# A graph network with gathered rows: more tiles fetched by SyncE, a lead of twenty tiles at first, and sixteen tiles gathered from the raw input

## The diff under test

- `FORE` goes from 40 to 48. The first 16 of these tiles (`RAW`) are gathered from the input x itself, and so need not wait for `x0_table`. VectorE takes mean and variance of the gathered rows, and ScalarE norms them in place, between the evacuations of table 0.
- SyncE fetches 7 tiles of layer 0 (114 to 411) and 8 of layers 1 and 2 (64 to 411), where it was 6 in each. In layer 0 it begins at its turn 44 instead of 56, ahead of the transfer of keys at turn 48; in the later layers at turn 12 instead of 16.
- GpSimd may be 20 tiles ahead of TensorE below tile 96, then 12 as before; `SLOTS`, the ring of gathered tiles, goes from 24 to 21.
- The pause behind a gather of the first `FORE` tiles is 288 words, where it was 320.

```diff
-SLOTS = 24
+SLOTS = 21
-HEAD_PAUSE = 320
+HEAD_PAUSE = 288
-FORE = 40
+FORE = 48
+RAW = 16
+RAW_SD_AT = 6
+RAW_AT = 8
-FETCHED = (108, 166, 224, 282, 340, 398)
-FETCH_FROM = 56
-LATER_FROM = 16
+FETCHED = (64, 114, 164, 214, 264, 314, 364, 411)
+NOT_FIRST = 1
+FETCH_FROM = 44
+LATER_FROM = 12
+AHEAD_AT_FIRST = 20
+CATCHING_UP = 96
...
-    FETCH_TILES = [TILES * L + t for L in range(GIN) for t in FETCHED]
+    FETCH_TILES = [TILES * L + t for L in range(GIN) for t in FETCHED[0 if L else NOT_FIRST:]]
...
+            if t < RAW:
+                pe.wait_ge(s_raw, t + 1)
+            else:
+                pe.wait_ge(s_fore_row[t // BATCH], 16 * BATCH)
...
+        def raw_deviation(act):
+            act.wait_ge(s_raw_mv, 1)
+            nc.scalar.activation(raw_sd[:], raw_mv[:, :, 1], ACT.Sqrt, bias=vecs[:, 7:8]).then_inc(s_raw_sd, 1)
+
+        def raw_tile(act, t):
+            act.wait_ge(s_raw_nm, 1)
+            nc.scalar.activation(fore_rows[:, t, :], fore_rows[:, t, :], ACT.Relu, bias=raw_nm[:, t:t + 1],
+                                 scale=raw_rs[:, t:t + 1]).then_inc(s_raw, 1)
...
+        def raw_stats(dve):
+            for t in range(RAW):
+                if t % BATCH == 0:
+                    dve.wait_ge(s_fore_row[t // BATCH], 16 * BATCH)
+                done = nc.vector.bn_stats(raw_stat[:, t, :], fore_rows[:, t, :])
+            done.then_inc(s_raw_stat, 1)
+            dve.wait_ge(s_raw_stat, 1)
+            for t in range(RAW):
+                done = nc.vector.bn_aggr(raw_mv[:, t, :], raw_stat[:, t, :])
+            done.then_inc(s_raw_mv, 1)
+
+        def raw_norm(dve):
+            dve.wait_ge(s_raw_sd, 1)
+            nc.vector.reciprocal(raw_rs[:], raw_sd[:]).then_inc(s_raw_rs, 1)
+            dve.wait_ge(s_raw_rs, 1)
+            nc.vector.scalar_tensor_tensor(raw_nm[:], raw_mv[:, :, 0], -1.0, raw_rs[:], ALU.mult, ALU.mult
+                                           ).then_inc(s_raw_nm, 1)
...
             for t in range(FORE):
-                pool.indirect_dma_start(fore_rows[:, t, :], None, x0_table,
+                if t == RAW:
+                    pool.wait_ge(s_x0, 16 * GROUPS)
+                pool.indirect_dma_start(fore_rows[:, t, :], None, x if t < RAW else x0_table,
...
-                        if G % FREE == 0 and G >= FORE + AHEAD_OF_PE:
-                            pool.wait_ge(s_mm, (G + FREE - AHEAD_OF_PE - FORE) // FREE)
-                        if G in END_TILES or G in FETCH_TILES:
+                        ahead = AHEAD_AT_FIRST if G < CATCHING_UP else AHEAD_OF_PE
+                        if G % FREE == 0 and G >= FORE + ahead:
+                            pool.wait_ge(s_mm, (G + FREE - ahead - FORE) // FREE)
+                        if G in END_TILES + FETCH_TILES + ACT_TILES:
                             continue
...
                     evacuate(act, nc.scalar.copy, 0, b, 0)
                     evacuate(act, nc.scalar.copy, 0, b, 1)
+                    if b == RAW_SD_AT:
+                        raw_deviation(act)
+                    if RAW_AT <= b < RAW_AT + RAW:
+                        raw_tile(act, b - RAW_AT)
...
             nc.vector.tensor_tensor(key_near, key_f[:, 0:FORE], fore_at, ALU.subtract).then_inc(s_near, 1)
+            raw_stats(dve)
+            raw_norm(dve)
             dve.wait_ge(s_total, 1)
             nc.vector.tensor_scalar(flag[:, 0:1], ps_total[:, 0:1], 0.0, None, ALU.is_equal).then_inc(s_flag, 1)
```

More of the change, by code:

```diff
@@ L207, in gnn_kernel @@
     END_TILES = [TILES * L + TILES - 1 for L in range(GIN)]
-    assert 0 < ENDS <= REGS and AHEAD_OF_PE <= SLOTS
-    FETCHES = len(FETCHED)
-    FETCH_TILES = [TILES * L + t for L in range(GIN) for t in FETCHED]
-    assert HEAD < FETCH_FROM < FETCHED[0] and FETCHED[-1] < TILES - 1 and FETCHED[0] > LATE_TILES
+    assert 0 < ENDS <= REGS and AHEAD_OF_PE <= AHEAD_AT_FIRST < SLOTS
+    FETCH_TILES = [TILES * L + t for L in range(GIN) for t in FETCHED[0 if L else NOT_FIRST:]]
+    assert HEAD < FETCHED[NOT_FIRST] and FETCHED[-1] < TILES - 1 and FETCHED[0] > LATE_TILES
+    ACT_TILES = []
+    fetch_cols_of = sorted({G % TILES for G in FETCH_TILES + ACT_TILES})
+    FETCHES = len(fetch_cols_of)
     def fetch_at(L):
         turns = [[] for _ in range(TILES)]
-        for n, t in enumerate(FETCHED):
-            since = FETCHED[n - 1] if n else (LATER_FROM if L else FETCH_FROM)
+        mine = FETCHED[0 if L else NOT_FIRST:]
+        for n, t in enumerate(mine):
+            since = mine[n - 1] if n else (LATER_FROM if L else FETCH_FROM)
             room = t - FETCH_AHEAD - since
             for i in range(P // REGS):
-                turns[since + room * i // (P // REGS)].append((n, i))
+                turns[since + room * i // (P // REGS)].append((t, i))
         return turns
     def gathered(G):
-        return sum(1 for g in range(FORE + (G - FORE) % SLOTS, G + 1, SLOTS) if g not in END_TILES + FETCH_TILES)
+        return sum(1 for g in range(FORE + (G - FORE) % SLOTS, G + 1, SLOTS) if g not in END_TILES + FETCH_TILES + ACT_TILES)
     key_rows = nc.dram_tensor("key_rows", (1, HALO + COLS * P), I16, kind="Internal").ap()
@@ L289, in gnn_kernel @@
         rest = sb("rest", [P, 4 * P])
+        raw_stat = sb("raw_stat", [P, RAW, 6])
+        raw_mv = sb("raw_mv", [P, RAW, 2])
+        raw_sd = sb("raw_sd", [P, RAW])
+        raw_rs = sb("raw_rs", [P, RAW])
+        raw_nm = sb("raw_nm", [P, RAW])
         slow = sb("slow", [P, 2, HEAD_PAUSE])
@@ L440, in gnn_kernel @@
         s_nm0 = sem("s_nm0")
+        s_raw_stat = sem("s_raw_stat")
+        s_raw_mv = sem("s_raw_mv")
+        s_raw_sd = sem("s_raw_sd")
+        s_raw_rs = sem("s_raw_rs")
+        s_raw_nm = sem("s_raw_nm")
+        s_raw = sem("s_raw")
         s_x0 = sem("s_x0")
@@ L608, in fore_tile @@
             pe.wait_ge(s_fore_sel, t + 1)
-            pe.wait_ge(s_fore_row[t // BATCH], 16 * BATCH)
+            if t < RAW:
+                pe.wait_ge(s_raw, t + 1)
+            else:
+                pe.wait_ge(s_fore_row[t // BATCH], 16 * BATCH)
             for j, at, in_window, width in key_pieces(t):
@@ L1133, in fetch_ends, with fetch_rows @@
                 sp.dma_start(end_rows[p:p + 1, :], h_tables[L][ds(row, 1), :]).then_inc(s_end, 16)
-        def fetch_rows(sp, L, n, i):
-            turn = FETCHES * L + n
+        def fetch_rows(sp, L, t, i):
+            turn, n = FETCH_TILES.index(TILES * L + t), fetch_cols_of.index(t)
             if i == 0 and turn >= OWN_ROWS:
                 sp.wait_ge(s_mm, cdiv(FETCH_TILES[turn - OWN_ROWS] + 1 - FORE, FREE))
-            found = [sp.alloc_register(f"row{L}_{n}_{p}") for p in range(REGS * i, REGS * i + REGS)]
+            found = [sp.alloc_register(f"row{L}_{t}_{p}") for p in range(REGS * i, REGS * i + REGS)]
             sp.load(found, fetch_line[n:n + 1, REGS * i:REGS * i + REGS])
@@ L1223, in _ @@
                         sp.wait_ge(s_idx, 1)
-                        for n, t in enumerate(FETCHED):
+                        for n, t in enumerate(fetch_cols_of):
                             sp.dma_start(fetch_cols[n:n + 1, :].rearrange("o p -> p o"), idx[:, t:t + 1]
@@ L1247, in _ @@
                             wait_table(sp, 0)
-                        for n, i in turns[t]:
-                            fetch_rows(sp, L, n, i)
+                        for column, i in turns[t]:
+                            fetch_rows(sp, L, column, i)
                     for b in range(BLOCKS):
```

## The program it belongs to

```python
h = relu(layernorm(x))
for W, root, bias in three_layers:                 # rgcn_conv
    out = h @ root + bias
    for r in range(8):
        msg = where(edge_type == r, (h @ W[r])[src], 0)
        agg = segment_sum(msg, dst, N)
        out = out + agg / maximum(count of such edges at dst, 1)
    h = relu(out)
x = x + h
h = relu(layernorm(x))
z = relu((h + segment_sum(h[src], dst, N)) @ W1 + b1) @ W2 + b2
out = x + batchnorm(z) * gamma + beta + h
```

## Where the time went without the edit

| | |
|---|---|
| time, median of 3 runs | 1864.16 us (1863.48 to 1866.09) |
| the profiled execution | 1862.27 us, its span 1860.2 us |
| granted TensorE clock, mean | 0.641 |
| GpSimd busy | 1591.8 us (86%) |
| TensorE busy | 1272.7 us (68%) |
| VectorE busy, ScalarE busy | 879.8 us (47%), 651.9 us (35%) |
| chain that ended last | GpSimd 72%, TensorE 10%, issue 10%, DMA 5% |
| rows fetched by SyncE | 2304 (18 tiles) |
| gathers from the tables | 1187 tiles (1165 and 22) |
| TensorE idle until a gather landed | 515.1 us in 705 waits |

### Profiler output for the unedited kernel

How to read it: one execution, slowest core, us unless ns; L and a number is a source line. 1 busy time by engine, 2 the same in 40 slices (tenths; PEclk the granted TensorE clock), 3 DMA queues, 4 the chain that set the end, 5 groups by cost and what they waited for, 6 DMA issues and landing times.

```text
span 1860.2 us, 25731 instructions
## 1 busy us (share of the span) xinstructions
PE 1272.7 (68%) x4592; PEld 839.9 (45%) x4614; DVE 879.8 (47%) x3270; ACT 651.9 (35%) x1146; POOL 1591.8 (86%) x2463
## 2 busy tenths in 40 slices
PE   7888574747475777677666767786566566667677
PEld 3474343534344454344433434455444444444444
DVE  5794664444543366666675766652222212122213
ACT  5404100000000377777777777732011111102123
POOL 5888788888888888888888888888888888888881
PEclk9896755555555655656575657565566675757688
DMA  7923233323332311313131222231111111111111
GB/s 241 292 80 89 79 94 105 105 82 93 95 93 69 102 47 45 92 47 92 47 92 46 80 59 81 58 102 46 47 46 47 47 47 45 47 47 47 46 45 46
DMA packets 74973, 144.71 MB, mean 78 GB/s; under 512 B 26373, under 2 KB 42244, under 8 KB 74804
## 3 DMA queue, kind: packets, MB, share of 16 engines
q0 software_dynamic: 39264, 80.49, 17.1%
q1 hardware_dynamic: 35108, 61.87, 9.9%
q10 hardware_dynamic: 432, 0.64, 0.1%
HBM read 100.23 MB, written 42.67 MB: 77 GB/s over the span
## 4 chain that ended last, share of the span: by engine, by line
POOL 72%; PE 10%; issue 10%; DMA 5%; DVE 2%; SPq 1%; ACT 1%; DVEq 0%; POOLq 0%; ACTq 0%
POOL rows L1310 53%; POOL slow L1295 19%; PE ps_h L558 3%; DMA rows<-h_table,idx 3%; PE ps_agg L593 2%; PE ps_a L611 1%; PE ps_agg L648 1%; DMA h_table<-stage 1%; PE ps_a L700 1%; PE ps_agg L622 1%; PE ps_h L700 1%; SPq L1144 1%; DVE sel L995 0%; ACT early L764 0%; PE ps_a L634 0%
## 5 line engine op out<-in xcount | busy, mean ns | idle before, releaser
L1310 POOL DMA_INDIRECT rows<-h_table,idx x1165 | 1113.9, 956 | 202.5 <-issue 186.1
L593 PE MATMUL ps_agg<-sel,rows 128*128 128x64 f32 (+11 forms) x2740 | 738.5, 385 | 526.1 <-DMA rows<-h_table,idx 515.1
L593 PEld LDWEIGHTS ps_agg<-sel,rows 128*128 128x128 f32 x2740 | 617.1, 286 | 841.9 <-DMA rows<-h_table,idx 667.4
L995 DVE TENSOR_SCALAR sel<-iota,early,norm 128x64 f32<-128x64 f32 x1186 | 409.6, 404 | 463.1 <-PE ps_agg L593 461.4
L1295 POOL MEMSET slow<- 128x264 f32 (+1 forms) x1227 | 417.1, 340 | 0.7
L1091 DVE TENSOR_TENSOR early<-ps_a,early 128x300 f32 x416 | 197.8, 475 | 196.9 <-PE ps_a L680 190.2
L877 ACT ACTIVATE scratch<-scratch,ones 128x300 bf16<-128x300 f32 x416 | 223.5, 537 | 96.7 <-PE ps_a L680 95.5
L883 ACT ACTIVATE scratch<-iota,code_lo 128x300 f32<-128x300 f32 x416 | 226.4, 544 | 12.5
L558 PE MATMUL ps_h<-w_all,xT 128*128 128x512 f32 x300 | 212.2, 824 | 5.4 <-ACT stage L784 5.1
L973 DVE TENSOR_SCALAR_CACHE_REDUCE agg_s<-scratch,key_f 128x256 bf16<-128x256 int16 x416 | 195.3, 477 | 11.8 <-DMA scratch<-key_rows 10.3
L680 PE MATMUL ps_a<-scratch 128*128 128x300 bf16 x416 | 173.9, 419 | 2.5 <-DVE early L1091 1.7
(11 more groups left out here) (160 smaller groups left out, 759.0 us busy)
## 6 DMA issues: line engine op xcount, KB each, us to landing
own_rows<-h_table SPq DMA_DIRECT2D x2304, 0.5 KB
h_table<-stage SPq DMA_DIRECT2D x65, 512.0 KB, 2.8
rows<-h_table,idx POOLq DMA_INDIRECT x1165, 2.5
scratch<-key_rows SPq DMA_DIRECT2D x26, 544.0 KB, 4.2
h_table<-scratch SPq DMA_DIRECT2D x10, 512.0 KB, 6.5
x_rows<-in_x SPq DMA_DIRECT2D x6, 256.0 KB, 6.1
w_all<-in_W SPq DMA_DIRECT2D x3, 512.0 KB, 6.4
x_table<-early SPq DMA_DIRECT2D x6, 256.0 KB, 2.3
```

The costliest lines, as they stand in the source:

```text
L593: mm = nc.tensor.matmul(sums_of(L, k)[:, at:at + width], mine, sel[edges, G % SELS, in_window:in_window + width], start=False, stop=(t == ...
L995: done = nc.vector.tensor_scalar(mine, here, dst, weight, ALU.is_equal, ALU.mult)
L1310: pool.indirect_dma_start(rows[:, slot, :], None, table, bass.IndirectOffsetOnAxis(ap=column, axis=0)).then_inc(landed, 16)
```

## On the chip

The kernel needs nearly the same time, 0.25% less.

The kernel took 1860.19 us (median of 8 runs, 1857.8 to 1863.63), the kernel before 1864.43 us (8 runs, 1860.19 to 1866.09). The ratio is 0.9975, 95% interval 0.9965 to 0.9985: a gain of about 4 us, with an interval that excludes 1, where 26 us were forecast and 1830 us was the low end of the range and 1849 us the high one.

The account below looks back on a forecast made before the run. GpSimd's gathers were taken to bound the kernel from 85 us until layer 2's last gather, 1.45 us per tile. 1864 - 11.6 - 7.3 - 8.3 + 1.5 = 1838 us, 8 times in 10 between 1830 and 1849 us.

Parts of the forecast that it names:

- Begun near 7 us: Start of layer 0: without the idle 16.2 us, 48 tiles gathered ahead are out by about 77 us, ahead of 85 us.
- The delay of table 0, put at 1.5 us: Writing of table 0: ScalarE's 16 extra activations and two more column transfers delay that table by 1.5 us.
- the strongest way to a slower kernel: VectorE's flag behind the raw tiles' norm: ScalarE's deviation late, table some 30 us later, time near 1869 us; slower 0.03.
- 8 x 1.45: GpSimd's gathers: eight more tiles gathered ahead of the table take 11.6 us off the path.
- 5 x 1.45: GpSimd's gathers: five more tiles fetched by SyncE (23 for 18) take off 7.3 us.
- The two old waits, 8.3 us: GpSimd's waits for TensorE, 2.46 and 6.12 us less 0.16 us of issue each: removed, saving 8.3 us.
- milder miss: Layers with stores: SyncE falls behind with tiles 50 apart instead of 58; TensorE waits for rows, GpSimd for TensorE; unpriced.

## Looking back

### Why the prediction was wrong

The main cause: the 13 gathers saved gave back their 18.9 us, and the late first gather from the table of layer 0 took 15.7 us of it away, as the raw gathers do not begin early. It came at 100.63 us instead of 84.96 us. The second cause: SyncE's last fetched tile of a layer came late, and GpSimd waited 9.4 and 4.2 us at the turns to layers 1 and 2, where the change had just removed two waits of 8.3 us.

- **"Begun near 7 us" failed.** The prediction let the 16 gathers from x start without the wait for the table of normed rows. The change adds that wait ahead of the 17th gather, but leaves the old one standing ahead of the first, an unchanged line that the diff does not show. The gathers began at 22.8 us. That alone delays the first gather from the table by 9.2 us: with the raw gathers left out, GpSimd was through with its 48 early gathers only at 94.1 us, where the first from the table had come at 85.0 us before. On top of it VectorE must take the statistics of these rows before it sets the flag behind which the rest of table 0 is written: it set it at 51.2 us instead of 38.9 us, SyncE waited 12.2 us for it with the stores of table 0, and ScalarE 13.8 us for the statistics in the midst of its evacuations. With the one wait taken away the gathers began at 7.3 us, the flag came at 41.2 us, the first gather from the table at 91.0 us, and the kernel took 1852.0 us instead of 1860.2 us. With the raw gathers left out it took 1856.6 us. So this step was worth 8.2 us of the time in the kernel as it stood. It is not the whole miss, for 1852.0 us is still 3 us above the range.
- **The delay of table 0, put at 1.5 us, was 15.7 us.** The prediction named this chain, with ScalarE as its late link and a delay of 30 us, as the strongest way to a slower kernel, and gave a slower kernel a chance of 0.03. The chain was right and its late link another: the gathered rows came last, at 47.6 us, and ScalarE's deviation followed the statistics at once. With the early start the first gather came at 91.0 us in one kernel and at 85.5 us in another that is alike in this stage, against 99.8 to 100.6 us in three with the late start. So the late start accounts for 9.6 to 15.1 us of the delay; the rest, at most 6 us, is no more than the scatter of table 0 between single executions.
- **"8 x 1.45" and "5 x 1.45" held as prices.** 1174 gathers stood where 1187 had, at a mean distance of 1.457 us against 1.456 us.
- **The two old waits, 8.3 us, went as forecast; others came in their place.** GpSimd waited 9.4 us at the turn to layer 1 and 4.2 us at the turn to layer 2. The prediction had the cause as its milder miss, SyncE falling behind with tiles 50 apart, but gave it no term in the sum. SyncE issues a batch of 16 rows in 6.4 to 6.5 us; with the load of the indices the next one begins 8.0 us after its start where they follow at once, and 9.2 us after it with a store between. A tile's eight batches are thus 64 to 74 us, to which transfers of keys come, and a stretch of 50 tiles lasts 49 x 1.457 = 71 us. SyncE's waits in layer 0 (200 to 640 us) fell from 88.8 to 23.6 us, those for evacuations from 74.1 to 8.3 us. TensorE waited up to 10.2 us for the fetched tiles, and each such wait was covered by GpSimd's lead of 12 tiles until the last one, at the end of the layer, where the next layer's first gathers wait for TensorE. At the turn to layer 2 the store of the new table that GpSimd waits for was issued right behind the last rows of the last fetched tile, and GpSimd went on 2.92 us later. With that one tile given back to GpSimd in layer 0 the wait at the turn to layer 1 was gone, SyncE's waits for evacuations were 73 us again, and the kernel took 1855.8 us. With the last tile moved to 400 and the others drawn closer, it took 1867.8 us: both waits at the turns shrank, but TensorE's wait for one of the earlier tiles, 19.4 us, outlasted GpSimd's lead. The new fetches alone, on the kernel before, brought it from 1864.5 to 1861.3 us, of the 7.3 us that the saved gathers are worth.
- **Both together.** With the early start, and tile 411 given back in layers 0 and 1, the kernel took 1841.2 us: first gather at 85.5 us, 11 gathers fewer than before, no wait of over 0.6 us. That lies 3 us above the forecast and inside its range, but it is another program than the one predicted: with the early start alone, which is what the prediction had in mind, the two late waits stayed (9.0 and 4.5 us) and the kernel took 1852.0 us.

For SyncE, the share of the DMA engines did not warn: it was 0.31 between 205 and 640 us before and after. The Trainium skill ("DMA: Bandwidth & Descriptors", Rules for kernel authors) says that spreading DMAs over several issuing engines adds no bandwidth and only saves the sequencer's issue time. The trace agrees in kind: the five more tiles cost GpSimd no issue any longer, and SyncE's issue time of 0.40 us for each row of 512 bytes became what the fetched tiles wait for.

What stays open: why table 0 was whole at 85 us in some profiled executions and at 88 to 91 us in others. Between 55 and 62 us, with the DMA engines busy for 0.93 and 0.95 of the time, an execution with the table at 91.0 us moved 140 GB/s and one with the table at 85.5 us moved 306 GB/s; what slowed the transfers there is not shown. How far SyncE's lateness at the end of a layer comes from its load, and how far from stores and key transfers that stand ahead of the rows in its order, is not separated either.

### What to carry to other kernels

When an early start is what a change lives on, read the whole program ahead of the new instruction, not the diff: a wait that should have moved can still stand there, and the first row of that engine's timeline shows it. When a change puts new work ahead of a flag or a semaphore that others hang on, price it by what that work waits for (here gathered rows, the last of which came only 9 us after the flag was due), not by its own duration. When work is shifted to an idle helper engine, sum up its queue for each stage and watch its waits for others shrink (here from 88.8 to 23.6 us): its lateness hides behind the main engine's lead until a point, such as a layer's end, where no lead is left.

### What the runs showed of the hardware

A gather of 128 rows from the tables lands 2.5 us after its issue in the median of the kernel before. While table 0 was being written it took longer: in the kernel with the early start the 32 gathers from the table of normed rows landed after 6.0 us in the median. In the same kernel the 16th raw gather was issued at 30.4 us, and VectorE's statistics waited until 37.6 us for the eight gathers of which it was the last. A plain DMA of one 512-byte row took SyncE 0.40 us to issue (6.45 us for 16), over two fifths of what GpSimd needed for the gather of 128 such rows (0.956 us).
